# Attention values computed with the weights moving: transposed products in 32-column groups, sums of weights from products with ones, lower halves on POOL

### What is the reference?

```python
# B, SQ, SKV = 2, 2048, 154; 16 heads of 32; D = 512
def attention(q, c, W_kv, b_kv, W_o, b_o):          # q = layernorm(x), c = ctx
    kv = (c @ W_kv + b_kv).reshape(B, SKV, 16, 64).transpose(0, 2, 1, 3)
    k, v = jnp.split(kv, 2, axis=-1)
    qh = q.reshape(B, SQ, 16, 32).transpose(0, 2, 1, 3)
    logits = jnp.einsum('bhqd,bhkd->bhqk', qh, k) / sqrt(32)
    attn = softmax(logits, axis=-1)
    values = jnp.einsum('bhqk,bhkd->bhqd', attn, v).transpose(0, 2, 1, 3).reshape(B, SQ, 512)
    return values @ W_o + b_o

x = x + tanh(g_xattn) * attention(layernorm(x), ctx, ...)
x = x + tanh(g_ffn) * moe(layernorm(x), ...)        # 8 experts, each takes its best 1024 tokens
```

### Which lines change?

- The values come out transposed: the values of a head (32 columns) are stationary, and the weights of 512 queries move. Four heads write four groups of 32 partitions of one bank. The remaining keys of the four heads are one 128-column product each.
- The sums of weights come from products of the same kind with ones as the stationary operand, so that each sum lies in all 32 partitions of its head, in a second bank.
- VectorE takes the reciprocal of the whole 128x512 bank and multiplies the other bank with it. The reciprocal stands in slot s = 2, the product in slot s = 4.
- The PE transposes of the values and their bank are gone. ScalarE makes the upper half from SBUF in slot s = 0, and POOL instead of VectorE the lower half, in the same slot.
- Waits that ordered the use of the transpose bank are rewritten to fit.

```diff
@@ -137,10 +136,12 @@
         kr = sb("k_rest_stack", [P, B, H, DH], F16)
         es = sb("exps", [P, EXPS, TB])
         pp = sb("probs", [P, 2, 2, NL, TB], F16)
-        vmh = sb("v_main_hi", [P, B, H, VW], F16)
-        vml = sb("v_main_lo", [P, B, H, VW], F16)
-        vrh = sb("v_rest_hi", [P, B, DC, HC, VW], F16)
-        vrl = sb("v_rest_lo", [P, B, DC, HC, VW], F16)
+        vmh = sb("v_main_hi", [P, B, H, DH], F16)
+        vml = sb("v_main_lo", [P, B, H, DH], F16)
+        vrh = sb("v_rest_hi", [P, B, DC, HC, DH], F16)
+        vrl = sb("v_rest_lo", [P, B, DC, HC, DH], F16)
+        key_ones = sb("key_ones", [P, DH], F16)
+        rest_ones = sb("rest_ones", [P, HC, DH], F16)
         vh = sb("values_hi", [P, 2, DC, TB], F16)
         vl = sb("values_lo", [P, 2, DC, TB], F16)
         wo_raw = sb("wo_raw", [P, DC, D])
@@ -164,7 +165,7 @@
         ve = sb("var_eps", [P, 2, TT])
         rstd = sb("rstd", [P, 2, TT])
         mx = sb("max_logit", [P, TT, H])
-        rc = sb("recip_sum", [P, 2, 2, HC])
+        rc = sb("recip_sum", [P, TB])
         amax = sb("abs_max", [P, 7])
         top = sb("abs_max_all", [1, 4])
         powers = sb("powers", [1, 4, 2])
@@ -183,7 +184,7 @@
         po = ps("p_values", [P, 2, 512])
         ptr = ps("p_transposed", [P, 512])
         pw = ps("p_out", [P, 512])
-        po_t = po[:, :, 0:2 * HC * VW].rearrange("p u (t j w) -> p u t j w", t=2, j=HC)
+        sums_T, weight_sums = po[:, 0, :], po[:, 1, :]
         keys_T = [v[:, :, :].rearrange("p u (b n) -> p u b n", b=B) for v in (pl, po)]
         context_values = ((pw[:, :], po[:, 0]), (po[:, 1], po[:, 0]))
         scale_lanes = (pb[:, 0], po[:, 0], pw[:, :])
@@ -390,12 +392,12 @@
             order.settled()
             for tile, value in ((kr[0:STACK, :, :, :], 0.0), (ks[3 * DH:STACK, :, :, :], -1.0),
                                 (vrh[:, :, :, :, :], 0.0), (vrl[:, :, :, :, :], 0.0),
-                                (vmh[:, :, :, DH:VW], 1.0), (vml[:, :, :, DH:VW], 0.0),
+                                (key_ones[:, :], 1.0), (rest_ones[:, :, :], 0.0),
                                 (kr[3 * DH:STACK, 0, :, 0:KR], -1.0), (kr[3 * DH:STACK, 1, :, 0:KR], -1.0)):
                 order.mark(pool.memset(tile, value))
                 order.settled()
             for j in range(HC):
-                order.mark(pool.memset(vrh[j * DH:j * DH + KR, :, :, j, DH:VW], 1.0))
+                order.mark(pool.memset(rest_ones[j * DH:j * DH + KR, j, :], 1.0))
             order.settled()
             pool.sem_inc(stacks_ready, 1)
             pool.sem_inc(v_pads_ready, 1)
@@ -419,6 +421,11 @@
                 pool.wait_ge(l_free, n + 1)
                 pool.tensor_tensor(pp[:, 1, c % 2, s, :], es[:, n % EXPS, :], pp[:, 0, c % 2, s, :],
                                    ALU.subtract).then_inc(p_lo, 1)
+
+            def values_low(g, c):
+
+                pool.wait_ge(v_hi, g * DC + c + 1)
+                pool.tensor_tensor(vl[:, g % 2, c, :], val[:, c % 2, :], vh[:, g % 2, c, :], ALU.subtract).then_inc(v_free, 1)
 
             inverse_deviation(0, 0, mv1_ready, rstd1_ready)
             inverse_deviation(1, 0, mv1_ready, rstd1_ready)
@@ -434,6 +441,10 @@
                         residual_base(g, BASE_AT.index(i))
                     if exists(g) and exists(tile_of(g, i)[0]):
                         probs_low(*tile_of(g, i))
+                    if i == 0 and exists(g - 1):
+                        values_low(g - 1, DC - 1)
+                    if i % NL == 0 and i > 0 and exists(g):
+                        values_low(g, i // NL - 1)
 
         @block.scalar
         def _(act):
@@ -477,8 +488,8 @@
 
             def values_high(g, c):
 
-                act.wait_ge(v_full, g * DC + c + 1)
-                act.activation(vh[:, g % 2, c, :], ptr[:, :], ACT.Copy).then_inc(v_hi, 1)
+                act.wait_ge(o_free, g * DC + c + 1)
+                act.activation(vh[:, g % 2, c, :], val[:, c % 2, :], ACT.Copy).then_inc(v_hi, 1)
 
             def normed(g, t):
 
@@ -538,9 +549,9 @@
                         act.activation(woh[:, :, :], wo_raw[:, :, :], ACT.Copy, scale=scl[:, 2, 0:1]).then_inc(wo_hi_done, 1)
                     if g == 0 and i == 5:
                         context_values_high(1)
-                    if i == 1 and exists(g - 1):
+                    if i == 0 and exists(g - 1):
                         values_high(g - 1, DC - 1)
-                    if s == 1 and c > 0 and exists(g):
+                    if s == 0 and c > 0 and exists(g):
                         values_high(g, c - 1)
                     if i in QUERIES_AT and exists(g + 2):
                         queries_high(g + 2, QUERIES_AT.index(i))
@@ -612,20 +623,18 @@
                 order.settled()
                 dve.tensor_tensor(mst[:, :, 32:32 + H], mx[:, :, :], mst[:, :, 0:H], ALU.subtract).then_inc(m_ready, 1)
 
-            def values(g, c, u):
-
-                dve.wait_ge(o_full, (g * DC + c) * 2 + u + 1)
-                order.mark(dve.reciprocal(rc[:, u, :, :], po_t[:, u, :, :, DH]))
-                order.settled()
-                dve.tensor_tensor(
-                    val[:, 2 * u:2 * u + 2, c * P:(c + 1) * P].rearrange("p t (j d) -> p t j d", d=DH),
-                    po_t[:, u, :, :, 0:DH], rc[:, u, :, :].unsqueeze(3).broadcast_to([P, 2, HC, DH]),
-                    ALU.mult).then_inc(o_free, 1)
-
-            def values_low(g, c):
-
-                dve.wait_ge(v_hi, g * DC + c + 1)
-                dve.tensor_tensor(vl[:, g % 2, c, :], ptr[:, :], vh[:, g % 2, c, :], ALU.subtract).then_inc(v_free, 1)
+            def reciprocals(g, c):
+
+                at_least(dve, o_free, g * DC + c)
+                dve.wait_ge(z_full, g * DC + c + 1)
+                dve.reciprocal(rc[:, :], weight_sums).then_inc(z_free, 1)
+
+            def values(g, c):
+
+                at_least(dve, v_free, g * DC + c - 1)
+                dve.wait_ge(o_full, g * DC + c + 1)
+                dve.wait_ge(z_free, g * DC + c + 1)
+                dve.tensor_tensor(val[:, c % 2, :], sums_T, rc[:, :], ALU.mult).then_inc(o_free, 1)
 
             def residual(g, t):
 
@@ -775,20 +784,14 @@
                         for block_of, n in islice(maxima_of, count):
                             maximum(block_of, n)
 
-                    if i == 0 and exists(g - 1):
-                        values(g - 1, DC - 1, 1)
-                    if s == 0 and c > 0 and exists(g):
-                        values(g, c - 1, 1)
-                    if s == 3 and exists(g):
-                        values(g, c, 0)
+                    if s == HC and exists(g):
+                        values(g, c)
                     maxima(1)
+                    if s == 2 and exists(g):
+                        reciprocals(g, c)
                     if i in RESIDUAL_AT and exists(g - 1):
                         residual(g - 1, RESIDUAL_AT.index(i))
                     maxima(1)
-                    if i == 1 and exists(g - 1):
-                        values_low(g - 1, DC - 1)
-                    if s == 1 and c > 0 and exists(g):
-                        values_low(g, c - 1)
                     if i in QUERIES_AT and exists(g + 2):
                         queries_low(g + 2, QUERIES_AT.index(i))
                     if i == 0 and exists(g - 2):
@@ -893,24 +896,30 @@
 
             def values_of(g, c, k):
 
-                u, t2 = divmod(k, 2)
+                rest_hi, rest_lo = (v[:, g % 2, c, :, :].rearrange("p j w -> p (j w)") for v in (vrh, vrl))
+                rest_one = rest_ones[:, :, :].rearrange("p j w -> p (j w)")
+
+                def heads(out, values, z, start):
+                    for j in range(HC):
+                        own = key_ones[:, :] if values is None else values[:, g % 2, c * HC + j, :]
+                        pe.matmul(out[j * DH:(j + 1) * DH, :], own, pp[:, z, c % 2, j, :], start=start, stop=False)
+
                 if k == 0:
                     pe.wait_ge(p_lo, tile_number(g, c, HC) + 1)
-                if t2 == 0:
-                    at_least(pe, o_free, (g * DC + c) * 2 + u - 1)
-                tok, base = slice(k * P, (k + 1) * P), t2 * HC * VW
-                for j in range(HC):
-                    out, h = po[:, u, base + j * VW:base + (j + 1) * VW], c * HC + j
-                    pe.matmul(out, pp[:, 0, c % 2, j, tok], vmh[:, g % 2, h, :], start=j == 0, stop=False)
-                    pe.matmul(out, pp[:, 0, c % 2, j, tok], vml[:, g % 2, h, :], start=False, stop=False)
-                    pe.matmul(out, pp[:, 1, c % 2, j, tok], vmh[:, g % 2, h, :], start=False, stop=False)
-                out = po[:, u, base:base + HC * VW]
-                rest_hi, rest_lo = (v[:, g % 2, c, :, :].rearrange("p j w -> p (j w)") for v in (vrh, vrl))
-                pe.matmul(out, pp[:, 0, c % 2, HC, tok], rest_hi, start=False, stop=False)
-                pe.matmul(out, pp[:, 0, c % 2, HC, tok], rest_lo, start=False, stop=False)
```

(62 more changed lines are left out.)

### What does the profiler show before the change?

One profiled execution on the slowest core, in us unless ns is written; L12 is line 12 of the kernel. 1 busy time (PEld: TensorE's weight loads), 2 busy tenths in 40 slices (PEclk: granted clock), 3 DMA queues, 4 the chain that ended last, 5 costly groups with the idle time before them and its releaser, 6 DMA issues.

```text
span 2013.9 us, 28052 instructions
## 1 busy us (share of the span) xinstructions
PE 1842.0 (91%) x10242; PEld 1417.2 (70%) x10242; DVE 813.0 (40%) x1598; ACT 644.1 (32%) x976; POOL 738.3 (37%) x518
## 2 busy tenths in 40 slices
PE   7678888886289999999999999999999999999997
PEld 4245444443168888888888888888888888888885
DVE  4687777654724223323322432242233223323221
ACT  2376666662022231133123213312321231232111
POOL 2166666673053452145034314503430541244011
PEclk8679999988589999999999999999999999999998
DMA  4323333322032333134033313312330441233011
GB/s 154 90 78 117 117 117 117 96 85 85 21 120 74 82 101 75 32 101 114 11 71 104 83 14 106 106 32 60 102 97 1 105 111 42 48 101 82 6 21 21
DMA packets 142424, 156.06 MB, mean 77 GB/s; under 512 B 16554, under 2 KB 94762, under 8 KB 142302
## 3 DMA queue, kind: packets, MB, share of 16 engines
q1 hardware_dynamic: 127966, 120.71, 19.6%
q0 software_dynamic: 14336, 33.56, 8.5%
HBM read 106.89 MB, written 33.55 MB: 70 GB/s over the span
## 4 chain that ended last, share of the span: by engine, by line
PE 72%; DVE 2%; POOL 1%; issue 0%; DMA 0%; ACT 0%; DVEq 0%; POOLq 0%
PE p_hidden L1694 12%; PE p_results L1707 12%; PE p_hidden L1696 12%; PE p_hidden L1695 12%; PE p_results L1709 12%; PE p_results L1708 12%; PE p_tokens_T L1682 1%; PE p_counts L1643 1%; PE p_counts L1662 0%; PE p_counts L1682 0%; DVE carried L1462 0%; DVE gathered L1457 0%; POOL out_rows L1307 0%; DVE gathered L1470 0%; DVE onehot_p L1540 0%
## 5 line engine op out<-in xcount | busy, mean ns | idle before, releaser
L1568 DVE CAST hidden_hi<-hidden 128x512 fp32r<-128x512 f32 x256 | 127.5, 498 | 988.9 <-ACT hidden L1372 988.9
L1372 ACT ACTIVATE hidden<-p_hidden,b_T 128x512 f32<-128x512 f32 x256 | 176.3, 689 | 1042.3 <-PE p_hidden L1696 1042.3
L1291 POOL TENSOR_TENSOR weights_lo<-weights_raw,weights_hi 128x1024 fp32r<-128x1024 f32 x128 | 308.3, 2412 | 334.5 <-ACT weights_hi L1367 334.0
L1707 PE MATMUL p_results<-weights_hi,hidden_hi 128*128 128x512 f32 x1024 | 405.6, 396 | 0.0
L1694 PE MATMUL p_hidden<-tokens_hi,weights_hi 128*128 128x512 f32 x1024 | 400.0, 391 | 1.5 <-DVE tokens_lo L1575 1.5
L1695 PE MATMUL p_hidden<-tokens_lo,weights_hi 128*128 128x512 f32 x1024 | 399.3, 390 | 0.0
L1696 PE MATMUL p_hidden<-tokens_hi,weights_lo 128*128 128x512 f32 x1024 | 399.3, 390 | 0.0
L1709 PE MATMUL p_results<-weights_hi,hidden_lo 128*128 128x512 f32 x1024 | 399.2, 390 | 0.0
L1708 PE MATMUL p_results<-weights_lo,hidden_hi 128*128 128x512 f32 x1024 | 399.0, 390 | 0.0
L1307 POOL DMA_INDIRECT out_rows<-results,index_scatter x64 | 100.3, 1567 | 493.0 <-ACT results L1384 477.3
L420 POOL TENSOR_TENSOR probs<-exps,probs 128x512 f16<-128x512 f32 x160 | 188.9, 1185 | 137.1 <-ACT probs L463 135.3
(11 more groups left out here) (262 smaller groups left out, 1937.6 us busy)
## 6 DMA issues: line engine op xcount, KB each, us to landing
weights_raw<-in_w SPq DMA_DIRECT2D x256, 256.0 KB, 2.9
x_in<-in_x SPq DMA_DIRECT2D x8, 1024.0 KB, 5.4
x_rows<-in_x SPq DMA_DIRECT2D x8, 1024.0 KB, 5.6
q_stack<-q_hi SPq DMA_DIRECT2D x64, 128.0 KB, 2.9
out_rows<-x_rows SPq DMA_DIRECT2D x8, 1024.0 KB, 4.2
normed_rows<-x_normed SPq DMA_DIRECT2D x8, 1024.0 KB, 4.4
q_stack<-q_lo SPq DMA_DIRECT2D x32, 128.0 KB, 2.8
q_stack<-in_wkv SPq DMA_DIRECT2D x4, 512.0 KB, 4.9
```

The lines of the kernel that those rows point to most:

```text
L1291: pool.tensor_tensor(wl[:, c, :], raw[:, c % RING, :], wh[:, c, :].bitcast(F32), ALU.subtract).then_inc(w_lo, 1)
L1372: act.activation(hf[:, s % 2, :], p1[:, s % 2, :], ACT.Relu, bias=b1t[:, bass.ds(e * FC + s % FC, 1)]).then_inc(relu_done, 1)
L1568: order.mark(dve.tensor_copy(hh[:, s % 2, :], hf[:, s % 2, :]))
L1707: pe.matmul(py[:, t, :], hh[:, s % 2, tok], wh[:, c, D:2 * D], start=c == 0, stop=False)
```

### What were the times without the change?

| | before |
|---|---|
| time, median of 3 | 2014.91 us (2014.42 to 2015.76) |
| the profiled execution | 2015.62 us, span 2013.9 us |
| PE busy | 1842.0 us, 91% of the span |
| weight loads of PE busy | 1417.2 us, 70% |
| VectorE (DVE) busy | 813.0 us, 40% |
| ScalarE (ACT) busy | 644.1 us, 32% |
| POOL busy | 738.3 us, 37% |
| granted TensorE clock, mean | 0.955 of full speed |

### Faster or slower?

New time over old: 1.0237, so slower.

| | before | after |
|---|---|---|
| time, median of 4 | 2015.34 us | 2063.88 us (2062.91 to 2064.35) |
| ratio | 1 | 1.0237 (95% interval 1.022 to 1.0255) |
| first product of the expert stage starts at | 495.2 us | 544.9 us |
| mean granted TensorE clock | 0.955 | 0.947 |

A forecast was written before the change was run, and what follows sets the result against it. VectorE was to become the bound, unevenly loaded. About 25 chunks at 1.0 us more gave 25 us, plus a few us for longer chunk tails at the ends: 2041 us predicted, range 2016 to 2070, slower 0.85.

The forecast's parts named there:

- PE gains next to nothing: On PE, per chunk: new products cost 2.2 us if four column groups run side by side, against at most 2.5 before.
- 512 columns take about 3.5 us: On VectorE: the 128x512 reciprocal takes about 3.5 us, at 6.6 ns a column from reciprocals of 8 and 32 columns.
- The chunk then holds 11.3 us of VectorE work, against a period of 11.5: VectorE, steady attention stage: 9.0 us a chunk, less 1.9 removed, plus 4.2 added, makes 11.3 against a period of 11.5.
- 12.5 us a chunk where the maxima run, 1.0 more than before, in 25 chunks: 25 us: Attention chunks with maxima, about 25: uneven VectorE work delays maxima, residuals and PE; 12.5 us each, 25 us in all.
- Little change in the last seven chunks: Last seven attention chunks: little change expected, because their VectorE load is light.
- POOL has room: On POOL: it takes 1.2 us more work a chunk and has room for it.
- The strongest way to the other side: Removed PE, ScalarE, VectorE round trip had set the period; VectorE packs 11.3 us gaplessly: about 2004 us; chance of faster 0.10.

### Why the direction and the range were right, and the estimate short

The change was forecast to be slower, 2041 us with a range of 2016 to 2070; it took 2063.9 us against 2015.3. (A block of 512 queries is 20 slots, a chunk is five slots and four heads; there are 8 blocks, 32 chunks.)

**Main cause.** The reciprocal of a whole 128x512 bank, 3.35 us on VectorE in each of 32 chunks, where two of 128x8 (0.2 us each) had done before. With this reciprocal cut to 32 of its 512 columns (below: the short reciprocal) and all else as in the change, the kernel took 2019.4 us: 44.5 of the 48.5 us hang on its width. The kernel before with nothing but such a reciprocal added took 2122.4 us. Giving each sum of weights to 32 partitions by a product with ones is cheap on PE, but dividing then works on 32 times as many distinct places: 512 columns of all partitions instead of 16.

**"PE gains next to nothing."** Right. Forecast were 2.2 us a chunk for the new products, measured 2.4 us at full clock, against about 2.4 before. Products in four column groups do run side by side: the next four start 0.22 us later.

**"512 columns take about 3.5 us."** Right, measured 3.35. It was worked out from two narrow reciprocals in the trace before, 195 ns for 8 columns and 353 ns for 32. A column of the reciprocal costs (3347 - 349)/480 = 6.2 ns, from the means of 512 and of 32 columns, where one of the product takes (678 - 424)/256 = 1.0 ns. The Trainium skill, VectorE: DVE Perf Modes, section "First, the fixed hardware budget", says that the reciprocal is an iterative divide with a repeat count of 8. The runs agree in so far as it is six times dearer than a product; that the repeats are the reason, no run here shows.

**"The chunk then holds 11.3 us of VectorE work, against a period of 11.5."** Nearly. The period before was 11.9 us (47.5/4), as not quite 13 chunks pass in 150 us; so VectorE held 9.3 us of it before (117.4/150 of 11.9) and 11.6 after (128.7/150 of 13.6), 2.3 more, as forecast. What was left out is that the norm operations get longer beside POOL. One kind took 662 ns on average before, 833 ns after, and 1108 ns with the short reciprocal; the other 962, 1027 and 1176 ns. With the short reciprocal that is about 9 us in 150 ((1108 - 662) x 14 + (1176 - 962) x 12 ns), most of what VectorE was to save. It is not all POOL's new subtraction of the lower half: of those 14 norms ten ran beside its old subtraction for the weights alone (0.99 to 1.11 us) and four beside the new one as well (1.3 us). No run put the new subtraction back on VectorE.

The change without its wide reciprocal is no faster than before (1.0015, interval 1.0005 to 1.0025), with a steady block of 47.4 us against 47.5. Whether the longer norms are what keeps the block at that length was not tested: VectorE idles there in 35 of 150 us.

**"12.5 us a chunk where the maxima run, 1.0 more than before, in 25 chunks: 25 us."** This is the term that was too small: it was 54.2/4 = 13.6 us, against 11.9 before, 1.7 more, and 35 us had gathered by slot 5 of block 6. It was sized as if VectorE would fill its time almost to the top. It was busy only 129 of 150 us. The engines hand work to each other in every slot, with one bank for the projection and two for the maxima, so 3.35 us at the head of VectorE's queue stop PE (2.19 us idle in slots 7 and 8 for the residual behind the reciprocal), and PE, which comes back late and at half its clock, stops VectorE (1.22 and 2.72 us). Cut into four parts the reciprocal gave 2045.5 us, 18.4 us less, although VectorE had more to do. Moved whole behind the residual it gave 2056.4 us: PE's longest wait for a residual fell to 0.8 us, but it then waited up to 3.5 us for the second norm, which stood behind the reciprocal of the next chunk. Over 256 columns it gave 2031.6 us: the second half of the columns costs 32 us, the first half 12.

**"Little change in the last seven chunks."** Wrong in size, and for two reasons. From the first exponential of block 6 to that of block 7 it is 44.9 us before, 51.7 in the change and 44.3 with the short reciprocal: this part is the width again. From there to the expert stage it is 81.5, 87.3 and 90.2 us: this part is the rest of the change, and it is what makes the form with the short reciprocal lose, after it had been 2.9 us ahead. That the chain of a chunk is longer (sums, reciprocal, product, upper and lower half follow one another) is the likely reason; no run isolated it.

**"POOL has room."** It has in sum (96 of 150 us), but VectorE's norms take up to 1.50 us beside its instructions, where they take 0.54 alone.

**The strongest way to the other side**, about 2004 us, was that the round trip over PE, ScalarE and VectorE had set the period. The runs speak against it: with the round trip gone and the reciprocal short, a steady block still takes 47.4 us.

What stays open: the split between the sum of VectorE's work, its clumping and TensorE's clock. Parts bring 18 us back, and 26 us of the 44.5 remain. The clock was 0.93 of full from 200 to 350 us in the change and with the reciprocal in four parts, 0.97 with 256 columns, 1.00 before and with the short reciprocal. In slots 7 and 8 seven products at 0.42 instead of 0.22 us make 1.4 us a block, an estimate for this one place. A bound for the whole, also an estimate: 0.93 means the lower level, half the speed, for about 21 of the 150 us, and that can cost half of it at most, some 3.8 us in a block of 54.2. A block is 6.8 us longer than with the short reciprocal, so the clock is not all of it; but with the reciprocal in four parts, where a steady block takes about 51.4 us, it could be nearly all that is left. No run held the clock up alone.

### What carries over to other kernels?

Before a sum is spread over partitions so that dividing needs no broadcast, take the price of the reciprocal by its columns from the narrow ones in the trace, and divide in the layout where the sums are few. In a kernel whose engines share slots and single banks, an operation that is longer than a slot can cost time although its engine has idle time enough (here VectorE had 2.6 us idle in a chunk and got 2.3 us more work, and a chunk became 1.7 us longer): look at what stands behind it in its engine's queue, and expect the engine that waited to be waited for next. An engine with idle time on average is no room for a long instruction.

### What did the runs show of the hardware that was not expected?

VectorE's normalization of one tile, from SBUF to SBUF, takes about 0.54 us alone and up to 1.50 us beside POOL. In the kernel after, VectorE, once with no instruction of POOL at the same time and once beside it:

```profile
263.01 0.53 DVE L591 TENSOR_SCALAR x_normed<-x_in,mean_var,rstd 128x512 f32<-128x512 f32 x1
...
268.69 1.50 DVE L591 TENSOR_SCALAR x_normed<-x_in,mean_var,rstd 128x512 f32<-128x512 f32 x1
```

and POOL, after the new subtraction:

```profile
267.46 1.33 POOL L428 TENSOR_TENSOR values_lo<-values,values_hi 128x512 f16<-128x512 f32 x1
268.75 1.15 POOL L422 TENSOR_TENSOR probs<-exps,probs 128x512 f16<-128x512 f32 x1
```

The Trainium skill, SBUF — State Buffer, section "SBUF: two separate sides", says that VectorE and GpSimd (POOL) share a pair of ports, which whichever starts first holds for its whole instruction, if VectorE's is in a mode that uses two ports. The trace agrees that the norm is held up by POOL, but it ended 0.29 us after POOL's instruction (269.90 to 270.19), less than the 0.54 us that it takes alone. Which mode the norm is in, no run here shows.

TensorE's clock, which stood at the upper level (2.4 GHz) all through 200 to 350 us before, was at the lower one (1.2 GHz) after the 2.19 us of idle that ended at 275.39 us: a product of 512 columns starts about every 0.42 us from there to 278.61 us, and every 0.22 us again from 278.87 us, after it had worked without a pause. The granted clock (before the DMA share) in two of these microseconds:

```profile
276.00:277.00 1.00, 1.00 (x5) 0.39 (x3) 0.00 (x0) 0.00 (x0) 0.00 (x1) 0.50 0.00 0
...
279.00:280.00 1.00, 1.00 (x11) 0.53 (x10) 0.00 (x0) 0.28 (x1) 0.00 (x0) 1.00 0.00 0
```
